# Other starting bytes for the weight tiles xT and fea

## What was changed

The eight tiles of xT and the eight of fea are each allocated 16 elements (64 bytes) wider, and the tile proper begins 2, 12, 4 or 14 elements inside, by slot. The moving operands W0, W1 and W2 stay on a multiple of 128 bytes. Since every allocation of four slots grows by 256 bytes, nod, WB, h and all later tiles keep their phase modulo 128.

```diff
+        def placed(name, starts=(2, 12, 4, 14)):
+            return [t[:, o:o + C] for t, o in zip(slots(name, C + 16, FR), starts)]
...
-        xT_hi, xT_lo = slots("xT_hi", C, FR), slots("xT_lo", C, FR)
+        xT_hi, xT_lo = placed("xT_hi"), placed("xT_lo")
         nod_hi, nod_lo = slots("nod_hi", C, FR), slots("nod_lo", C, FR)
-        fea_hi, fea_lo = slots("fea_hi", C, FR), slots("fea_lo", C, FR)
+        fea_hi, fea_lo = placed("fea_hi"), placed("fea_lo")
```

## What the kernel has to compute

```python
x = _layernorm(x + _L0_gnn_ref(...))   # (adj @ (x @ W + b)) / adj.sum(-1)
x = _layernorm(x + _L1_gnn_ref(...))   # relu((adj @ x) @ kernel) * mask
x = _layernorm(x + _L2_gnn_ref(...))   # relu((An @ x) @ kernel + bias), An = adj + I, scaled by 1/sqrt(degree)
x = _layernorm(x + _L3_gnn_ref(...))   # attention: H = sum over k of (T^k x) @ Wk[k] + bk[k], T normalised alpha
```

## Where the time went without the edit

| | before |
|---|---|
| median of 3 runs | 552.0 us (551.99 to 552.16) |
| profiled execution, its own time | 552.23 us |
| its span | 550.3 us |
| granted TensorE clock, mean | 0.996 |
| PE busy | 533.9 us (97%), 4064 matmuls |
| PEld busy | 508.4 us (92%), 4064 weight loads |
| DVE busy | 495.5 us (90%) |
| ACT busy | 414.4 us (75%) |
| POOL busy | 462.1 us (84%) |
| PE share of the chain that ended last | 84% |
| longest wait of PE | 1.6 us |

### Its profile

The page is one execution under the profiler, slowest core; times in us unless marked ns, Lnnn a source line. Parts: engine busy times, 40 slices in busy tenths (PEclk is TensorE's granted clock), DMA queues, the critical chain, the costliest instruction groups (busy, mean ns, idle before and its releaser), DMA issues.

```text
span 550.3 us, 12273 instructions
## 1 busy us (share of the span) xinstructions
PE 533.9 (97%) x4064; PEld 508.4 (92%) x4064; DVE 495.5 (90%) x1223; ACT 414.4 (75%) x927; POOL 462.1 (84%) x574
## 2 busy tenths in 40 slices
PE   8899999999999999999999999999999999999984
PEld 7799999999999999999999999999999998999883
DVE  5998989989899888999989998998989988899987
ACT  5587788687876878677876978868787687965675
POOL 4899998989988999889989889898998889582454
PEclk9999999999999999999999999999999999999998
DMA  8734012250042301332105411234003210200004
GB/s 312 247 102 135 2 39 82 94 172 19 19 125 84 133 19 38 119 110 95 38 19 152 138 34 38 72 99 172 19 19 118 92 59 2 59 20 2 0 1 152
DMA packets 25222, 44.73 MB, mean 81 GB/s; under 512 B 3184, under 2 KB 3824, under 8 KB 25200
## 3 DMA queue, kind: packets, MB, share of 16 engines
q1 hardware_dynamic: 25056, 44.19, 24.8%
q10 hardware_dynamic: 144, 0.26, 0.1%
HBM read 36.05 MB, written 8.39 MB: 81 GB/s over the span
## 4 chain that ended last, share of the span: by engine, by line
PE 84%; DVE 11%; issue 2%; ACT 1%; POOL 1%; DMA 1%; POOLq 0%; DVEq 0%
PE pair L293 37%; PE ring L283 13%; PE ring L285 12%; PE ring L284 12%; PE ring L362 2%; PE pair L283 2%; PE pair L284 2%; PE pair L285 2%; DVE stats_ L1223 2%; PE ring L386 1%; DVE ring L1305 1%; DMA P<-w_dram 1%; DVE fea_lo L1215 1%; DVE nod_lo L1263 1%; DVE X L1311 1%
## 5 line engine op out<-in xcount | busy, mean ns | idle before, releaser
L668 ACT ACTIVATE X<-X,nmr_,rstd_ 128x256 f32<-128x256 f32 x190 | 102.4, 592 | 47.5 <-POOL nmr_ L964 47.4
L947 POOL TENSOR_TENSOR rstd_<-powin_,minus_half 128x2 f32<-128x2 f32 (+1 forms) x124 | 98.9, 800 | 33.1 <-DVE nmean_ L1231 33.1
L1223 DVE BATCH_NORM_STATS2 stats_<-X 128x6 f32<-128x512 f32 x128 | 89.8, 706 | 1.2
L283 PE MATMUL ring<-adj_hi,nod_lo 128*128 128x256 f32 x256 | 73.4, 287 | 2.3 <-DVE nod_lo L1258 1.6
L283 PE MATMUL ring<-W_hi,fea_lo 128*128 128x256 f32 x256 | 72.4, 283 | 0.8 <-DVE fea_lo L1215 0.3
L285 PE MATMUL ring<-adj_hi,nod_hi 128*128 128x256 f32 x256 | 71.3, 279 | 0.0
L284 PE MATMUL ring<-adj_lo,nod_hi 128*128 128x256 f32 x256 | 71.3, 278 | 0.0
L284 PE MATMUL ring<-W_lo,fea_hi 128*128 128x256 f32 x256 | 71.0, 277 | 0.0
L285 PE MATMUL ring<-W_hi,fea_hi 128*128 128x256 f32 x256 | 71.0, 277 | 0.0
L585 ACT ACTIVATE fea_hi<-ring 128x512 fp32r<-128x512 f32 x96 | 56.6, 591 | 18.3 <-PE ring L285 12.4
L1215 DVE TENSOR_TENSOR fea_lo<-ring,fea_hi 128x512 fp32r<-128x512 f32 x96 | 63.7, 681 | 5.7 <-ACT fea_hi L585 5.6
(11 more groups left out here) (124 smaller groups left out, 1909.0 us busy)
## 6 DMA issues: line engine op xcount, KB each, us to landing
adj_in<-adjT_dram SPq DMA_DIRECT2D x64, 256.0 KB, 2.7
xT_in<-xT_dram SPq DMA_DIRECT2D x32, 256.0 KB, 3.6
X<-x_dram SPq DMA_DIRECT2D x32, 256.0 KB, 2.6
out_dram<-X SPq DMA_DIRECT2D x32, 256.0 KB, 2.0
P<-wk_dram SPq DMA_DIRECT2D x3, 256.0 KB, 3.8
P<-w_dram SPq DMA_DIRECT2D x2, 256.0 KB, 4.8
X<-bk_dram SPq DMA_DIRECT2D x3, 128.0 KB, 4.2
P<-w_dram ACTq DMA_DIRECT2D x1, 256.0 KB, 3.9
```

The lines of the kernel that those rows point to most:

```text
L283: mm(o, lhs(1, t, i), rhs(0, t), start=t == 0, stop=False)
L668: half = nc.scalar.activation(nodes(target)[:, t, :], nodes(source)[:, t, :], ACT.Identity, scale=rstd[l][g][:, t:t + 1], bias=nmr[l][g][: ...
L947: tt(rstd[l][g][:, 0:n], powin[l][g][:, 0:n], minus_half[:, 0:n], ALU.pow).then_inc(rstd_ready[l], 1)
L1223: nc.vector.bn_stats(stats[l][g][:, :], by_turns(x3(g, last) if l == 3 else X[l][g])).then_inc(st_ready[l], 1)
```

## Forecast, written ahead of the run

The prediction took TensorE, busy 97% of the span, as the bound: 1,920 weight loads times a step change of 0 to 1 ns gave 0 to 2 us, so practically no change, 552.3 us, range 549 to 558 us.

## On the chip

Change in run time: +3.2%.

The changed kernel takes 569.9 us (median of 4 runs, 569.09 to 570.02) against 552.0 us (4 runs, 551.51 to 552.16): a ratio of 1.0321, 95% interval 1.0304 to 1.0337. It is slower by 17.9 us. The profiled execution took 569.86 us, its span is 568.0 us, the granted clock 0.996.

A forecast was written before the change was run, and what follows sets the result against it.

The forecast's parts named there:

- TensorE bounds the kernel where the change acts, so the sum is 1,920 times the change of one step.: Weight loads from xT and fea, all on TensorE's path: 1,920 times the step's change, 1 ns of step being 1.9 us.
- The step hardly changes, 0 to 1 ns.: Matmuls with xT or fea as weights: start-to-start step changes by 0 to 1 ns, 0 to 2 us in all.
- The product of h by alpha: Its second half reads 8 bytes further on; triplets took 0.36 and 0.35 us, read as a step change near zero.
- The 113 ns taken for the products by fea: With W1 moving and fea as weights, three matmuls take 0.34 us, 113 ns for one.
- The writers show no price: they are behind no wait of note.: ScalarE, VectorE and GpSimd writing the moved xT and fea tiles: no price expected.
- Slower in the strongest way: xT and fea fall to a step of 119 ns, 559 us.: Products by xT and fea: off-grid starts cost a further weight-load piece, 6 ns on 1,152 matmuls, 6.9 us, 559 us.
- The range of 549 to 558 us and 0.34 for slower.: Whole kernel: 552.3 us predicted, range 549 to 558 us; chance 0.34 of being slower by over 0.2%.

## Looking back

### Why the prediction was wrong

**The cause outright.** The change costs 17.9 us because xT begins 8 bytes past a multiple of 16 in slots 0 and 3. GpSimd's subtraction xT_lo = xT_in - xT_hi takes 1.09 us there in place of 1.29 (in slot 0 every time) and ends early. GpSimd then starts its next instruction just ahead of a narrow VectorE instruction, which lasts 1.2 us instead of 0.17, and in each group of four graphs the loop falls into a slower rhythm (68.1 us in place of 65.4). With xT_hi of slot 0 moved alone, and nothing else, the kernel took 560.4 us, and with the whole change but xT of slots 0 and 3 at multiples of 16 bytes it took 551.4 us. So the 8 bytes are needed for all of the loss and are enough for a little under half of it. The other half, beyond the 8 us of the one tile, arises only together with other new phases, by a later encounter of the same kind that makes TensorE wait 2.2 us a group. Which of the phases it needs stays open. That the way leads over GpSimd's shorter subtraction is read from the order in the traces: with the one tile moved, it is the first instruction of its neighbourhood to differ, and the long VectorE instruction starts 1.2 us behind its start. A run without any moved byte speaks for the same way: with the old placement and three narrow VectorE instructions given a second tensor input, the kernel took 568.2 us, with waits of TensorE of the same 2.3 us.

**"TensorE bounds the kernel where the change acts, so the sum is 1,920 times the change of one step."** This is the step that failed. TensorE was busy 97% of the span, but VectorE was at 90% and GpSimd at 84%, and the order of these two decides how long VectorE's instructions last. Small shifts put VectorE on the path: it had 34% of the chain after, 11% before, and TensorE waited 13.5 us more for nod_lo, a tile that VectorE writes.

**"The step hardly changes, 0 to 1 ns."** Mis-sized. The product of h by alpha, whose second half reads 8 bytes further on, was taken as the measure for other phases. It showed no difference between its halves, but its step was long in both, about 119 ns. The 113 ns taken for the products by fea were one of two steps that these products already had before the change, 113 to 114 or 118 ns. Measured was a growth of the mean step by 3 to 4 ns in the products by W0, W1, W2 and WB and practically none by WA, about 5.4 us in all. But this term isn't paid either: with only fea moved, its steps as long as after the change, the kernel took 550.2 us, 1.8 us less than before.

**"The writers show no price: they are behind no wait of note."** The sentence looked for an instruction that gets longer and delays TensorE. What came was one that gets shorter, on an engine with slack, and takes something that another engine was about to use.

**"Slower in the strongest way: xT and fea fall to a step of 119 ns, 559 us."** The step came nearly as told, 118 ns, and the time was not made of it. With xT at multiples of 16 bytes TensorE had the same steps and the kernel took 551.4 us. This case also lay outside the stated range, which ended at 558 us.

**The range of 549 to 558 us and 0.34 for slower.** Every term in it was a direct price of the tiles that move. A change of rhythm of the loop, 2.7 us a group, was not among the cases, though the profile before had a sign of it: 20 of 128 and 6 of 32 of VectorE's narrow instructions of 128x2 elements (powin and mask) already lasted up to 0.49 us, each until the end of a GpSimd instruction.

### What to carry to other kernels

Where VectorE and GpSimd are both near 90%, look for narrow VectorE instructions whose duration has two values, and note by how much they start ahead of a long GpSimd instruction; here an instruction of 128x2 elements took 0.17 us when it came 0.08 us ahead of one, and 1.19 us once that one started 0.2 us sooner against it. Such a kernel can lose 3% by a change whose first effect is an instruction that gets faster, so compare the distance in time of the same product from group to group before pricing the change itself. Test a placement one tile at a time: here the loss hung on one tile that no price of TensorE's step pointed to.

### What the runs showed of the hardware

- GpSimd's subtraction of two 128x512 float32 tiles took 1.26 to 1.32 us with the operand xT_hi at 64, 48 or 80 bytes modulo 128, and 1.08 to 1.11 us with it at 72 or 56, where no wait came into it (with waits up to 1.75 and 1.55 us); the place of the result alone (72) changed nothing, 1.30 us.
- A VectorE instruction of 128x2 elements, with one or with two tensor inputs from SBUF, lasted 0.15 to 0.17 us when GpSimd did not hold it up, and up to 1.36 us, to GpSimd's end, when it was held up by one instruction (2.1 us by two). Not all that began behind were held up. The 96 that read PSUM in each of the traces before and after the change stayed at 0.14 to 0.17 us.
- TensorE's step in float32r products of 256 columns had two levels, 113 to 114 and 118 ns, for weights at 64 bytes modulo 128, in one and the same kernel. Of the 96 products by W0, W1 and W2, 73 were at the lower one before the change, 51 with the tiles only wider, and 32 with xT_lo of slot 0 alone moved to 72. With xT and fea at 72, 48, 80 and 56 none was below 115 ns. What chooses the level, no run shows.
- A loop whose instructions and order don't change can keep one of several periods: about 65.0, 65.4, 66.7 or 68.1 us, and it changed from 65.5 to 65.0 or from 66.7 to 65.7 us inside one execution.
